# A transformer block on one core: unused 128-row products in the fill, and the second batch's first row turns and projections moved earlier

## What was changed

Five products of a 128-row weight tile with 256 columns, whose result nobody reads, are issued ahead of batch 0, and one more after each tile of its units 0 and 1. They write a bank that is not used before unit 2. In batch 0 alone, `turn_x` and `take_x` of batch 1 move from unit 1 (tiles 8 and 12) to unit 0 (the same tiles), and the two `project_qk` of batch 1 from unit 2 (tiles 8 and 12) to unit 1 (tiles 4 and 8). The other batches keep their places.

```diff
--- before.py
+++ after.py
@@ -143,6 +143,7 @@
         mlp_in, bc_in, qk_rows_in = sem("mlp_in"), sem("bc_in"), sem("qk_rows_in")
         ident_zero, ident_ok, consts_ok = sem("ident_zero"), sem("ident_ok"), sem("consts_ok")
         rows_turned, cols_ok, mod_mm, mod_step = sem("rows_turned"), sem("cols_ok"), sem("mod_mm"), sem("mod_step")
+        unused_ok = sem("unused_ok")
         hidden_mm, hidden_rows_ok = sem("hidden_mm"), sem("hidden_rows_ok")
         rows_perm, v_ones_ok = sem("rows_perm"), sem("v_ones_ok")
         bias_mm, bias_ok, v_bias_ok = sem("bias_mm"), sem("bias_ok"), sem("v_bias_ok")
@@ -213,6 +214,14 @@
             m = TILES * unit + t
             return next(k for k in range(1, 5) if shifted_bank(0, (m - k) // TILES % UB, (m - k) % TILES)
                         is shifted_bank(0, unit, t))
+
+        def rows_at(i):
+
+            return ((0, 8), (0, 12)) if isinstance(i, int) and i == 0 else ((1, 8), (1, 12))
+
+        def next_at(i):
+
+            return ((1, 4), (1, 8)) if isinstance(i, int) and i == 0 else ((2, 8), (2, 12))
 
         def steps(i):
 
@@ -624,10 +633,10 @@
                             if (g, t) in ((1, 0), (1, 4)) and not (isinstance(i, int) and i == 0):
                                 take_v(i, t // G)
                         if live(i + 1, B):
-                            if (g, t) in ((1, 8), (1, 12)):
-                                take_x(i + 1, int((g, t) == (1, 12)))
-                            if (g, t) in ((2, 8), (2, 12)):
-                                take_qk(i + 1, int((g, t) == (2, 12)))
+                            if (g, t) in rows_at(i):
+                                take_x(i + 1, rows_at(i).index((g, t)))
+                            if (g, t) in next_at(i):
+                                take_qk(i + 1, next_at(i).index((g, t)))
                         if live(i - 1, B) and (g, t) in ((3, 0), (3, 8)):
                             take_attn(i - 1, int((g, t) == (3, 8)))
                         if not live(i, B) and (g, t) in ((0, 12), (1, 4)):
@@ -890,8 +899,8 @@
                             if (g, t) == (0, 7):
                                 mean_variance(i + 1, stats_ok)
                         if live(i + 1, B):
-                            if (g, t) in ((1, 9), (1, 13)):
-                                take_x(i + 1, int((g, t) == (1, 13)))
+                            if (g, t - 1) in rows_at(i):
+                                take_x(i + 1, rows_at(i).index((g, t - 1)))
                         if live(i - 1, B):
                             if (g, t) in ((3, 1), (3, 9)):
                                 take_attn(i - 1, int((g, t) == (3, 9)))
@@ -1066,6 +1075,8 @@
                          else 64 * i + 32 * (g // 2))
                 if t == 3 and not live(i, B):
                     wait(pe, max_ok, TILES * UNITS)
+                if t == 0 and isinstance(u, int) and u == 0:
+                    pe.wait_ge(unused_ok, AHEAD + TILES * LAG)
                 if live(i, B):
                     wait(pe, exp_ok, TILES * u + t + 1 - shifted_age(slot, t))
                 elif g == 0 and t < 4:
@@ -1077,6 +1088,14 @@
                 pe.matmul(shifted_bank(i, slot, t)[:, :], k_stack[rows, slot, pair, P * kt:P * kt + P],
                           q_stack[rows, slot, pair, :], start=True, stop=True).then_inc(shifted_ok, 1)
 
+            AHEAD = 5
+
+            def unused_products(count):
+
+                for _ in range(count):
+                    pe.matmul(shifted[1][:, :].rearrange("p (c d) -> p c d", c=C), wqkv["q"][0][:, 0, 0:P],
+                              wqkv["k"][0][:, :, :], start=True, stop=True).then_inc(unused_ok, 1)
+
             def batch(i):
                 for g in range(steps(i)):
                     s = UB * i + g
@@ -1086,6 +1105,8 @@
                                 score_matmul(i, g, t, s)
                             if not score and live(s - LAG, UNITS):
                                 shifted_matmul(i, g, t, s - LAG)
+                        if isinstance(i, int) and i == 0 and g < LAG:
+                            unused_products(1)
 
                         if isinstance(i, int) and i == 0:
                             if (g, t) == (0, 4):
@@ -1163,17 +1184,17 @@
                         wait(pe, v_next_ok, 2 * i + 1)
                         project_v(i, 1)
                 if live(i + 1, B):
-                    if (g, t) == (1, 8):
+                    if (g, t) == rows_at(i)[0]:
                         wait(pe, v_next_ok, 2 * i + 2)
                         turn_x(i + 1, 0)
-                    if (g, t) == (1, 12):
+                    if (g, t) == rows_at(i)[1]:
                         wait(pe, xm_lo_ok, 2 * i + 3)
                         turn_x(i + 1, 1)
-                    if (g, t) == (2, 8):
+                    if (g, t) == next_at(i)[0]:
                         wait(pe, xm_lo_ok, 2 * i + 4)
                         wait(pe, attn_ok, UB * i)
                         project_qk(i + 1, 0)
-                    if (g, t) == (2, 12):
+                    if (g, t) == next_at(i)[1]:
                         wait(pe, qk_ok, 4 * i + 5)
                         project_qk(i + 1, 1)
                 if live(i - 1, B):
@@ -1269,6 +1290,7 @@
                     last = pe.transpose(bank[:, P * t:P * t + P], xhat[:, t, P * c:P * c + P], ident[:, :])
                 last.then_inc(x2_turned, 1)
 
+            unused_products(AHEAD)
             over_batches(pe, batch)
 
 
```

## What the kernel has to compute

```python
xn = _modulate(_layernorm(x, ln1_w, ln1_b), shift_a, scale_a)
q = (xn @ wq + bq).reshape(B, S, H, hd).transpose(0, 2, 1, 3)      # k and v alike
scores = jnp.einsum('bhqd,bhkd->bhqk', q, k) / math.sqrt(hd)
attn = jax.nn.softmax(scores, axis=-1)
out = jnp.einsum('bhqk,bhkd->bhqd', attn, v)
x = residual + (out.transpose(0, 2, 1, 3).reshape(B, S, D) @ wo + bo)
xn = _modulate(_layernorm(x, ln2_w, ln2_b), shift_f, scale_f)
x = x + (jax.nn.gelu(xn @ w1 + b1, approximate=False) @ w2 + b2)
```

## Where the time went without the edit

| what | value |
|---|---|
| median of 3 runs | 713.3 us (712.89 to 713.62) |
| the profiled execution, its span | 713.03 us, 711.2 us |
| granted TensorE clock, mean | 0.976 of full |
| TensorE busy | 685.9 us (96%) |
| VectorE busy | 480.6 us (68%) |
| ScalarE busy | 448.5 us (63%) |
| maxima (L872 on VectorE) | 512, 682 ns each |
| exponentials (L607 on ScalarE) | 504, 599 ns each |

### Its profile

One profiled execution on the slowest core, in us unless ns is written; L12 is line 12 of the kernel. 1 busy time (PEld: TensorE's weight loads), 2 busy tenths in 40 slices (PEclk: granted clock), 3 DMA queues, 4 the chain that ended last, 5 costly groups with the idle time before them and its releaser, 6 DMA issues.

```text
span 711.2 us, 13953 instructions
## 1 busy us (share of the span) xinstructions
PE 685.9 (96%) x4269; PEld 414.5 (58%) x4269; DVE 480.6 (68%) x902; ACT 448.5 (63%) x857; POOL 276.4 (39%) x247
## 2 busy tenths in 40 slices
PE   8899999999999999999999999999999999999997
PEld 7644354444444444445444444433388999999996
DVE  4487978888888797887888878787234355535410
ACT  3325777677768767777776877776854554455442
POOL 6582072052225207306213421300065466655653
PEclk9857999999999999999999999999999999999999
DMA  5745321222112221222212221110000000000001
GB/s 194 197 89 190 83 55 47 53 60 67 47 45 58 65 57 45 48 64 57 56 45 49 67 64 47 46 47 3 1 1 1 30 31 29 0 29 29 29 0 60
DMA packets 25144, 38.94 MB, mean 55 GB/s; under 512 B 6646, under 2 KB 10012, under 8 KB 25116
## 3 DMA queue, kind: packets, MB, share of 16 engines
q1 hardware_dynamic: 22812, 32.55, 18.0%
q10 hardware_dynamic: 2304, 6.03, 2.3%
HBM read 8.67 MB, written 4.19 MB: 18 GB/s over the span
## 4 chain that ended last, share of the span: by engine, by line
PE 80%; DVE 12%; issue 5%; ACT 1%; POOL 1%; SPq 1%; DVEq 0%; DMA 0%; POOLq 0%; ACTq 0%
PE work L974 13%; PE pv L1041 13%; PE scores L974 13%; PE shifted L1077 12%; PE scores L1059 9%; DVE neg_max L872 8%; PE shifted L1284 6%; PE pv L1284 3%; PE scores L1284 3%; PE work L1030 2%; PE scores L987 1%; PE work L992 1%; DVE stats L724 1%; DVE resid L762 1%; PE work L1013 1%
## 5 line engine op out<-in xcount | busy, mean ns | idle before, releaser
L872 DVE TENSOR_REDUCE neg_max<-scores 128x1 f32<-128x512 f32 x512 | 328.2, 682 | 84.5 <-PE scores L1059 82.3
L607 ACT ACTIVATE probs<-shifted 128x512 f32<-128x512 f32 x504 | 279.6, 599 | 77.6 <-PE shifted L1077 75.0
L1059 PE MATMUL scores<-k_stack,q_stack 48*128 48x512 f32 x512 | 201.9, 475 | 13.1 <-DVE neg_max L872 11.2
L1077 PE MATMUL shifted<-q_stack,k_stack 50*128 50x512 f32 x504 | 195.3, 459 | 0.1
L1077 PEld LDWEIGHTS shifted<-q_stack,k_stack 50*128 50x128 f32 x504 | 80.8, 186 | 126.3 <-ACT probs L607 106.1
L1041 PE MATMUL pv<-probs,v_ones 128*32 128x512 f32 x1024 | 137.3, 608 | 0.3 <-ACT probs L607 0.2
L502 POOL TENSOR_TENSOR q_stack<-probs,q_stack 128x512 fp32r<-128x512 f32 x64 | 82.8, 1298 | 102.8 <-ACT probs L701 97.7
L1059 PEld LDWEIGHTS scores<-k_stack,q_stack 48*128 48x128 f32 x512 | 82.7, 192 | 36.3 <-DVE neg_max L872 32.0
L698 ACT ACTIVATE q_stack<-scores,b_now 128x512 fp32r<-128x512 f32 x64 | 44.1, 690 | 86.8 <-PE scores L974 86.8
L367 POOL TENSOR_TENSOR rstd<-mean_var,eps 128x4 f32<-128x4 f32 x16 | 3.2, 201 | 168.6 <-DVE mean_var L730 168.6
L739 DVE TENSOR_SCALAR xhat<-resid,mean_var,rstd 128x256 f32 (+1 forms) x36 | 36.6, 1079 | 25.0 <-POOL rstd L369 25.0
(11 more groups left out here) (202 smaller groups left out, 1133.6 us busy)
## 6 DMA issues: line engine op xcount, KB each, us to landing
q_stack<-q_hi SPq DMA_DIRECT2D x128, 64.0 KB, 2.2
k_stack<-k_hi SPq DMA_DIRECT2D x124, 64.0 KB, 2.2
q_stack<-q_lo SPq DMA_DIRECT2D x64, 64.0 KB, 2.2
k_stack<-k_lo SPq DMA_DIRECT2D x64, 64.0 KB, 2.2
out_dram<-resid ACTq DMA_DIRECT2D x8, 512.0 KB, 2.6
resid<-in_x_dram SPq DMA_DIRECT2D x1, 3072.0 KB, 10.2
probs<-in_L_cond_w_dram SPq DMA_DIRECT2D x2, 1024.0 KB, 7.2
resid<-in_x_dram ACTq DMA_DIRECT2D x1, 512.0 KB, 3.6
```

What stands on the lines that cost most here:

```text
L607: act.activation(probs[:, kt % 2, h, :], bank[:, :], ACT.Exp, scale=float(HD) ** -0.5).then_inc(exp_ok, 1)
L872: dve.tensor_reduce(neg_max[:, g % 2, col:col + 1], score_bank(g, t)[:, :], AX.X, ALU.max, negate=True).then_inc(max_ok, 1)
L1059: pe.matmul(score_bank(g, t)[:, :], q_stack[rows, g, pair, P * qt:P * qt + P], k_stack[rows, g, pair, :], start=True, stop=True).then_inc( ...
L1077: pe.matmul(shifted_bank(i, slot, t)[:, :], k_stack[rows, slot, pair, P * kt:P * kt + P], q_stack[rows, slot, pair, :], start=True, stop=T ...
```

## Timing with the edit

Change in run time: +3.1%.

The kernel with the change took 734.47 us (733.71 to 737.03, 4 runs) against 713.1 us before (712.56 to 713.62, 4 runs): ratio 1.0306, 95% interval 1.028 to 1.0332. It is slower by 21.4 us. The profiled execution took 737.03 us, the longest of the four, with a span of 735.2 us, 24.0 us over the span before.

A forecast was written before the change was run, and what follows sets the result against it. VectorE's maxima were taken to pace batch 0's first two units, TensorE to bound the unchanged steady part. Savings of 4.3 + 1.0 - 0.9 = 4.4 us gave 708.9 us, 8 times in 10 between 706.8 and 711.8.

The forecast's parts named there:

- An unused product costs 0.12 us at full clock and 0.24 us at half: Added products, taken as 256 columns from projections starting 0.23 us apart at 512: 3.8 us in units 0 and 1.
- They fit in the gaps of the maxima: Batch 0, units 0 and 1: the 3.8 us of added products fall mostly in gaps that VectorE's maxima leave.
- They hold the clock at full for most of the fill: Batch 0: the added products keep the granted clock at full, where it fell to 0.5 through unit 1 and beyond.
- Unit 2 gets 4.3 us shorter: Batch 0, unit 2: loses 12 projection products (2.8 us) and its half clock, taking 11.1 us instead of 15.4.
- Unit 1 gets 1.0 us shorter, unit 0 0.9 us longer: Unit 1: no row turns, projections half hidden at full clock, 11.5 us. Unit 0: VectorE waits for ScalarE's scaling, 0.9 us charged.
- The way to the other side, 714.5 us: Clock at half until unit 2: products cost 0.24 us each, unit 1 ends 5.5 us later, unit 2 gives back 4.3.

## Afterwards

### Why the prediction was wrong

The forecast was 708.9 us (706.8 to 711.8), faster with a chance of 0.85. Measured were 734.47 us, 21.4 us slower than before.

**The main cause: products of 128 rows alternate with scores of 48 rows, and then TensorE overlaps nothing.** The attention goes by units of 16 score tiles, one score product and one maximum each; units 0 and 1 of batch 0 got an unused product after every tile, and unit 2 is the first one behind them. In the kernel before, scores alternate between the two halves of the array's rows and run beside each other (three of them in 1.22 us at half clock, where one alone shows 0.79 us), and VectorE's maxima (one each 0.60 us) set the pace where no side work stands between them. With an unused product of 128 rows after each score, every product starts only after the columns of the one ahead and its own weight load: 0.43 us apart at full clock and 0.72 us at half, 0.86 or 1.45 us for a tile. With the 32 interleaved products cut to 48 rows in the other half, with columns and places kept, the kernel took 712.61 us, against 712.73 us for the kernel before. With the moved work undone and the unused products kept it took 734.18 us, with the moved work alone 713.18 us. The TensorEngine Tiling (Array Packing) page of the Trainium skill, Key Properties, says that changing the tiling mode drains TensorE; the trace agrees, with 0.44 us between the end of a load and the next one at half clock in the alternating stretch. It also says that different tiles can load and multiply in parallel, and the 48-row pairs, which start together, agree.

**The size follows from the rows.** In the profiled execution, 9 of the 32 tiles ran at full clock and 23 at half. Against 0.60 us for a maximum, that is an estimate of 9 x 0.26 + 23 x 0.85 = 21.9 us, near the 24.0 us by which that execution's span is longer and the 21.4 us of the medians. It leaves the side work between the tiles out. At full clock throughout it would be 32 x 0.26 = 8.3 us by the same estimate. The half clock thus multiplies the cost, but it is not its origin: the kernel before ran its two first units at half clock as well.

Step by step:

- *An unused product costs 0.12 us at full clock and 0.24 us at half.* This is the step that failed, twice, and the forecast's sum then had no term for the products at all; alone they measured 21.4 us (734.18 against 712.77 us). The products have 512 columns, not 256; read from the operand's shape, that would have given 0.23 us. But the larger miss was the spacing, which came from a run of six equal products. With all 37 in one piece they took 0.23 us each and the kernel 720.56 us; between scores they made the tile 0.86 to 1.45 us. With 256 columns the kernel still took 729.7 us, with 1.23 us a tile at half clock. So the misread width is 4.8 us of the miss.
- *They fit in the gaps of the maxima.* Not at either clock: 0.86 us a tile is already more than 0.60. VectorE was idle for 32.0 us between 27 and 80 us; in the kernel before it was for 11.3 us between 27 and 54 us.
- *They hold the clock at full for most of the fill.* Wrong: it fell to 0.5 about 33 us into the span, some 4 us later than before, with TensorE busy all the time, and was back for about 4 us only, from the end of the second projection on. All the forecast had to go by was one observation of the kernel before: the clock fell within two microseconds in which TensorE was busy for 1.13 us (it read the fall as coming after them; the mean clock of these two is already 0.78).
- *Unit 2 gets 4.3 us shorter.* With the moved work alone it was 12.1 us in place of 15.4, so 3.3 us shorter. In the change itself it was 15.2 us: without its own projections it ran at half clock until about 94 us, which took the gain.
- *Unit 1 gets 1.0 us shorter, unit 0 0.9 us longer.* With the moved work alone unit 1 was 13.5 us between its two transposes, 1.0 longer, and unit 0 closed 1.9 us later. The first projection, forecast at full clock, ran at half and held the scores up for 2.9 us, of which VectorE waited 2.59 us. The second ran at full clock and held them up for 1.6 us, of which VectorE waited 0.81 us: there the scores computed ahead did cover the half that had been allowed for. In unit 0 VectorE was forecast to wait for ScalarE's scaling; with the moves alone its waits name the scores instead (0.76, 0.58 and 0.40 us, each behind turns or small side products). With the 48-row products between the scores it did wait for ScalarE once, for 2.41 us. So the moves gave back 2.9 of their 3.3 us, and the kernel with them alone took 713.18 us, 1.0001 to 1.0021 of the kernel before: no gain.
- *The way to the other side, 714.5 us.* The condition named (half clock until unit 2) came true for all but about 10 us of the two units, but the price was again 0.24 us a product, in place of the 0.85 us by which a tile exceeds the pace of the maxima.

What stays open is why the clock fell. No profiled run held it at full through the fill; with the 48-row products, which cost nothing, it was 0.50 from 33 to 49 us all the same. So what the idea would have been worth with a full clock wasn't shown.

### What to carry to other kernels

Before putting work "into the gaps" of TensorE, look at what its neighbours in the queue are: where small products run two at a time in row halves, give the filler the same row split (48 rows in the free half cost nothing here, 128 rows cost 21 us). Take the spacing for an inserted product from a place in the trace where it follows the same kind of neighbour, and the column count from the operand's shape. Work moved from a stretch bound by TensorE to one bound by VectorE gains only as far as the score banks hold enough ready, at the clock of its new place: here a block of 2.9 us at half clock cost 2.59 us, and one of 1.6 us at full clock 0.81 us.

### What the runs showed of the hardware

- A 128-row and a 48-row product in alternation start 0.43 us apart at full clock and 0.72 us at half (512 columns); with 256 columns the 128-row one takes 0.51 us at half. That is load (0.29 us) plus columns (0.43 or 0.22 us), nothing hidden.
- Two 48-row products in different row halves start at the same time, and the next pair 0.43 us later at half clock, though a product of the next pair uses the same rows as one of the last: the load in those rows was hidden. So rows in use don't by themselves keep a load waiting. That leaves the change of the row split as what does, by elimination: no run varies it alone. The Trainium skill's page TensorE: Matmul & The Clock Gate, The mechanism, lists among what overlaps that a load does so with products in flight "only when row_grp differs", and names the background weight buffer as another case ahead of that. The first case alone doesn't fit these rows; the two together leave room for them. These pairs start 0.43 us apart, closer than a load (0.28 us) and its columns (0.43 us) one after the other could, and projections of all 128 rows start 0.23 us apart at full clock, with loads of 0.19 us that run beside the product ahead; the measurements decide here. From the kernel before:

```profile
22.21 0.39 PE L974 MATMUL shifted<-xm_hi,wk_hi 128*128 128x512 f32 x1
22.21 0.19 PEld L974 LDWEIGHTS shifted<-xm_lo,wk_hi 128*128 128x128 f32 x1
```

- The granted clock was 0.50 from 33 to 70 us with the profile showing TensorE busy all the time. Five products of 128 rows ahead of the scores and one after each of them didn't keep it at full; it fell at about 33 us, where it had fallen at about 29 us before. With 256 columns each it fell at about 29 us again, and with all 37 in one piece ahead, which ended at 35 us, between 37 and 38 us.
- One kernel, with the products in groups of four, gave 717.51 to 730.98 us in four runs, along with a mean clock of 0.986 to 0.961 (the longest time at the lowest clock): the same program was granted a different clock from run to run.
